# Who stores the row maxima, and where GpSimd takes the root, in a two-layer transformer kernel

**Profile.** The page is one execution under the profiler, slowest core; times in us unless marked ns, Lnnn a source line. Parts: engine busy times, 40 slices in busy tenths (PEclk is TensorE's granted clock), DMA queues, the critical chain, the costliest instruction groups (busy, mean ns, idle before and its releaser), DMA issues. The chain is left out here.

```text
span 1697.8 us, 29362 instructions
## 1 busy us (share of the span) xinstructions
PE 1241.4 (73%) x8698; PEld 840.4 (50%) x8806; DVE 1096.1 (65%) x3541; ACT 829.3 (49%) x1646; POOL 564.8 (33%) x658
## 2 busy tenths in 40 slices
PE   1549778877999484799823579888899643899970
PEld 0226445545565473688611235444455442788760
DVE  4647656656771667576537688877876356676772
ACT  1126445544556274676611256655666403676750
POOL 4101211211100542776146451110110254776076
PEclk9869889989999597899965789999999855999985
DMA  4713223223210201588714231212220112788322
GB/s 107 115 40 95 66 67 106 65 80 94 79 54 3 62 13 50 149 243 221 178 53 99 61 84 47 55 37 50 59 60 5 44 32 66 195 258 217 127 68 76
DMA packets 104819, 152.02 MB, mean 90 GB/s; under 512 B 24790, under 2 KB 78614, under 8 KB 101398
## 3 DMA queue, kind: packets, MB, share of 16 engines
q1 hardware_dynamic: 94684, 129.76, 27.7%
q0 software_dynamic: 9984, 20.47, 6.6%
HBM read 108.38 MB, written 41.80 MB: 88 GB/s over the span
## 5 line engine op out<-in xcount | busy, mean ns | idle before, releaser
L785 DVE CUSTOM_DVE_ANT_0 a_row_ps<-a_row_ps,a_rowbias 128x512 f32<-128x512 f32 (+3 forms) x512 | 234.9, 521 | 84.5 <-remote 46.4
L785 DVE CUSTOM_DVE_ANT_0 m_row_ps<-m_row_ps,m_rowmask 128x512 f32<-128x512 f32 (+3 forms) x512 | 234.6, 522 | 60.0 <-PE m_row_ps L562 36.5
L679 ACT ACTIVATE a_prob<-a_col_ps 128x512 f32<-128x512 f32 (+1 forms) x384 | 177.6, 527 | 89.3 <-PE a_col_ps L581 89.1
L679 ACT ACTIVATE m_prob<-m_col_ps 128x512 f32<-128x512 f32 (+1 forms) x384 | 174.3, 533 | 70.4 <-PE m_col_ps L581 70.1
L562 PE MATMUL a_row_ps<-a_ks,a_qs 128*128 128x384 bf16 (+3 forms) x488 | 107.9, 324 | 91.2 <-DVE a_rowmax L785 68.7
L562 PE MATMUL m_row_ps<-m_ks,m_qs 128*128 128x384 bf16 (+3 forms) x496 | 119.4, 323 | 69.7 <-DVE m_rowmax L785 43.6
L1545 DVE TENSOR_TENSOR f_hl<-f_hid,f_hh 128x512 fp32r<-128x512 f32 x124 | 88.0, 732 | 71.7 <-ACT f_hh L1358 70.1
L576 PE MATMUL a_col_ps<-a_qs,a_ks 128*128 128x256 bf16 (+3 forms) x475 | 119.5, 296 | 20.1 <-DMA a_qs<-maxima 20.0
L581 PE MATMUL a_col_ps<-a_keyhigh,identb 128*128 128x240 bf16 (+1 forms) x512 | 123.1, 255 | 8.4 <-issue 5.8
L576 PE MATMUL m_col_ps<-m_qs,m_ks 128*128 128x384 bf16 (+3 forms) x481 | 110.8, 305 | 19.3 <-DMA m_qs<-maxima 17.4
L562 PEld LDWEIGHTS a_row_ps<-a_ks,a_qs 128*128 128x128 bf16 x512 | 47.2, 101 | 144.8 <-DVE a_rowmax L785 105.8
(11 more groups left out here) (381 smaller groups left out, 3162.3 us busy)
## 6 DMA issues: line engine op xcount, KB each, us to landing
f_w<-w_halves SPq DMA_DIRECT2D x46, 512.0 KB, 5.2
g_w<-w_halves SPq DMA_DIRECT2D x46, 512.0 KB, 5.0
w_halves<-a_pair SPq DMA_DIRECT2D x18, 512.0 KB, 3.9
qk_parts<-a_qkp SPq DMA_DIRECT2D x48, 128.0 KB, 2.3
qk_parts<-m_qkp SPq DMA_DIRECT2D x48, 128.0 KB, 2.3
y_rows<-f_yrow SPq DMA_DIRECT2D x23, 256.0 KB, 4.9
y_rows<-g_yrow SPq DMA_DIRECT2D x23, 256.0 KB, 5.0
a_pair<-in_whole SPq DMA_DIRECT2D x18, 256.0 KB, 2.6
```

Source lines behind the costliest of these rows:

```text
L679: nc.scalar.activation(prob[PBUF[h]][:, SEQ * i:SEQ * i + width], col_ps[i][:, 0:width], ACT.Exp).then_inc(s["exp_done"], 1)
L785: ins = nc.vector.tensor_tensor_reduce(row_ps[i][:, col:col + width], row_ps[i][:, col:col + width], bias, 1.0, MASK, ALU.add, ALU.max, ro ...
```

**Timings so far.**

| what | value |
|---|---|
| time, median of 3 runs | 1703.04 us (1701.33 to 1708.47) |
| profiled execution, its own time | 1699.57 us |
| its span | 1697.8 us |
| TensorE (PE) busy | 1241.4 us, 73% |
| VectorE (DVE) busy | 1096.1 us, 65% |
| ScalarE (ACT) busy | 829.3 us, 49% |
| GpSimd (POOL) busy | 564.8 us, 33% |
| layer `a`, first to last maxima load (L412) | issued at 107.9 to 518.6 us |
| layer `m`, first to last maxima load (L412) | issued at 954.6 to 1311.6 us |
| L412 for the first half of heads, layer `a`, steps -1 to 2 | 107.93, 155.95, 216.04, 277.83 us |
| one maxima store on its queue (L409) | 0.29 us to issue |

**Task.**

```
x = x + attention_a(layernorm(x))   # T5 relative bias, causal
x = x + ffn(layernorm(x))           # 8 experts, top 2, and a shared one
x = x + attention_b(layernorm(x))   # causal, no relative bias
x = x + ffn(layernorm(x))           # the same weights again

attention: q, k, v = heads(xn @ Wq + bq), ...      # 16 heads of 8
           attn = softmax(q @ k.T (+ bias), causal) ; out = attn @ v ; out @ Wo + bo
x: (8, 512, 128) f32, all weights f32
```

**Patch.**

`load_max` on SyncE no longer issues the store of `mT`; ScalarE issues it on its own queue right after its copy, once the copy has signalled its end. SyncE waits for the store and issues the load. On GpSimd, in steps 1 to 5 of layer `a`, the split of the last tile of the step before moves from ahead of the root to behind it; in step 6, which has no root, it stays at the front.

```diff
--- before.py
+++ after.py
@@ -405,9 +405,6 @@
 
             def load_max(number, par, half, stored):
 
-                sp.wait_ge(s["work_read"], number + 1)
-                sp.dma_start(maxima[half], mT[:]).then_inc(s["m_stored"], 16)
-
                 sp.wait_ge(s["m_stored"], stored)
                 sp.dma_start(qs[par][MROW:MROW + 3, HH * half:HH * (half + 1), :],
                              maxima[half].rearrange("(a h) q -> a h q", a=3)).then_inc(s["m_loaded"], 16)
@@ -478,7 +475,7 @@
         @block.gpsimd
         def _(pool):
             def step(b, like, base):
-                if whole is not None and 1 <= like < NB - 1:
+                if whole is not None and like == NB - 2:
                     split_weights(b * SPLITS - 1)
                 if like == -2:
                     gather_rows(0, 0, 2)
@@ -495,6 +492,8 @@
                         nc.gpsimd.tensor_scalar(bias_qs[:], bias_q[:], scale, None, ALU.mult).then_inc(s["bq_scaled"], 1)
 
                         nc.gpsimd.memset(qs[0][:].bitcast(F32), 0.0).then_inc(s["q_set"], 1)
+                    if whole is not None and 1 <= like:
+                        split_weights(b * SPLITS - 1)
                     if like <= -1:
                         gather_rows(like + 3, 0, 1)
                     if like == 0:
@@ -702,7 +701,10 @@
                     if not (isinstance(n, int) and n == 0 and arg == 0):
 
                         act.wait_ge(s["m_stored"], n * 32 + 16 * arg)
-                    ins = nc.scalar.copy(mT[:], work[0:3 * HH, :].bitcast(BF16)[:, 0:SEQ])
+                    nc.scalar.copy(mT[:], work[0:3 * HH, :].bitcast(BF16)[:, 0:SEQ]).then_inc(s["work_read"], 1)
+                    act.wait_ge(s["work_read"], number + 1)
+                    act.dma_start(maxima[arg], mT[:]).then_inc(s["m_stored"], 16)
+                    return
                 else:
                     ins = nc.scalar.copy(ctxT[:], work[:])
                 ins.then_inc(s["work_read"], 1)
```

**Outcome.** The kernel now needs 3.8% less time.

The changed kernel takes 1638.47 us (median of 4 runs, 1637.46 to 1645.70) against 1704.87 us before (4 runs on the same chips, 1701.33 to 1708.47): ratio 0.962, 95% interval 0.9584 to 0.9656, so 59 to 71 us faster. The profiled span went from 1697.8 to 1635.5 us.

What follows compares the result with a forecast made beforehand. The prediction took the first attention layer to be held up by GpSimd splitting a late weight tile before the root. 1703 - 52 (root) - 5 (store) = 1646 us, plus 3 us slack: 1649 us, range 1637 to 1668 us.

Steps and rivals of the forecast that it cites:

- main term: First attention layer, steps 1 to 5: root first removes VectorE's 46.5 us wait and 5 x 1.2 us of slow matmuls, about 52 us.
- The terms of the store: Mostly second-layer waits and both layers' first maxima loads: earlier store gains, less ScalarE's cost, net about -5 us.
- The clock: First attention layer, after each stall: the same 32 TensorE matmuls take 3.59 us, later 2.36 us; 5 x 1.2 us to gain.
- The split behind the root causes no new wait: GpSimd: the split moves back about 1.3 us; the rest of q is due only near slot 6, so no new wait.
- The load of the maxima stays behind the half loads on SyncE's queue: First-load waits of 19.2 and 10.5 us keep most of their length, losing only 1.5 to 2 us each.
- the short waits in the second layer: Second attention layer: the shorter waits, 17.4 less 10.5 us, may lose 3 to 4 us.
- 2 us of cost on ScalarE: ScalarE pays 32 issues of about 0.3 us and as many waits for its own copy; charged 2 us as half idle.
- slack that would turn into other waits of TensorE: Whole kernel: 3 us added to the summed time of 1646 us for slack becoming other TensorE waits.
- The strongest way to a slower end: Late split delays rest of q and half stores, ScalarE's waits delay exponentials: 1713 us; chance of slower 0.02.

**Why the prediction was right, point by point.**

The forecast was 1649 us (1637 to 1668), 54 us faster; measured were 1638.47 us, 66 us faster, just inside the range, 1.5 us from its low end. The cause of the gain was named rightly and its main term was right to the microsecond. The terms of the store were 9 us too small together, so that the total still fell inside the range is in part luck.

- **The main cause: GpSimd waited for a weight tile with the root behind it.** GpSimd takes its work in program order; it waited for the load of a weight tile that it had to split, and the root of the next LayerNorm, for which VectorE and then TensorE waited, stood behind that split. The forecast was that five stalls of VectorE on GpSimd's root, 46.5 us in all, would go, and that 5 x 1.2 us of slow matmuls after them would go too: 52 us. Right: the first attention layer became 52.0 us shorter (434.4 to 382.4 us between its first and last exponential), and that is the main part of the 62.3 us between the two profiled spans. With only the root moved ahead of the split, and the stores left on SyncE, the kernel took 1649.49 us against 1707.46 us, ratio 0.9648 where the full change has 0.962, and that layer took 381.8 us. With the order left alone and only the tile's load moved ahead of the q and k loads for heads 8 to 15, VectorE's wait fell to 16.3 us and the kernel to 1672.06 us, because SyncE could issue the load 2.6 us and not 9.8 us after the store that frees the tile's buffer. So about two thirds of the wait came from that late load. The remaining 16.3 us go only when the root stands ahead of the split.
- **The clock.** The forecast took 1.2 us a step from one group of matmuls that ran 3.59 us after a stall and 2.36 us otherwise. Right in size: the layer's 52.0 us less VectorE's 46.5 us leave 5.5 us, 1.1 us a step, and the 1024 matmuls of this kind in the layer were busy for 82.4 us before and 76.0 us after, 1.3 us a step. That all of the 5.5 us is the clock is not shown; it is what the subtraction leaves. Before, TensorE stood idle for 8.9 to 10.6 us in four of these steps and 4.7 us in the fifth; in the 1.6 us behind such a stall its clock was granted at 0.50, the lower of its two levels, 1.2 GHz, and over the whole steps at 0.89 to 0.94. Now it is busy for 47.4 of 49 us in four of them and the clock reads 1.00 there, the upper level, 2.4 GHz. The Trainium skill, page "TensorE: Matmul & The Clock Gate", section "Part 1: The HAM clock gate", says that the gate is set by how busy the array has been of late; the trace agrees, with 1.00 at 97% busy against 0.89 to 0.94 with the stalls.
- **The split behind the root causes no new wait.** Right: GpSimd finishes it and is idle another 5.11 us before its next task, the last part of q's split into bf16 parts, is due.
- **The load of the maxima stays behind the half loads on SyncE's queue.** The forecast was that the waits for this load at the two layers' starts keep most of their length. Right: they shrank only from 19.22 to 16.26 us and from 10.50 to 8.79 us, 3.0 and 1.7 us, where 1.5 to 2 us each had been forecast.
- **The store's net of 5 us was too small.** Forecast were 3 to 4 us for the two starts, 3 to 4 us for the short waits in the second layer and 2 us of cost on ScalarE, and then 3 us were taken off for slack that would turn into other waits of TensorE. Measured: the two starts gave 3.0 and 1.7 us of wait; the short waits fell from 6.9 to 2.6 us, and the second layer, where only the store acts, became 6.5 us shorter (7.7 us with the store alone moved), so some 2 us more than its waits for the maxima; and neither the cost nor the slack shows. ScalarE does pay: the next exponential starts 0.94 to 1.03 us after the copy's start in layer `a` where it was 0.47 to 0.53 us, about 0.5 us each and some 16 us for all 32 (an estimate from the copies of that layer), but ScalarE is busy for only half the span. What part of it reaches the time was not measured apart; it is small enough for the store alone to make the kernel 24 us faster. With the measured terms the sum is -52.0 - 2.6 - 1.7 - 6.5 = -63 us, against -62.3 us between the two profiled spans and -66.4 us between the medians.
- **The parts don't quite add.** By the medians, moving the store alone brought 24 us of 1707 (ratio 0.9866, 0.9813 to 0.9919) and the root alone 58 us, together 82 us where the full change has 66 us. By the stages of the profiles it is less: 15.6 and 50.5 us, together 66 us, against 61.1 us for the same stages with the full change. The 5 us between these can be seen in the first layer: while the stalls are there an earlier store also brings the weight tile, VectorE's wait for the root falls from 46.5 to 39.6 us and the layer by 4.8 us; with the root first the layer is as long with the store moved (382.4 us) as without (381.8 us). That fits TensorE setting the pace there, since it is 96 to 97% busy in the steady steps of either. The rest of the difference between the medians lies just within what the intervals allow. How much the store is worth in the full change is left open: 5 us by the two ratios, 11 us by the stages (2.6 + 1.7 + 6.5).
- **The strongest way to a slower end** (the split late for the rest of q, and ScalarE's waits delaying the exponentials, 1713 us) didn't come. In the profile before, GpSimd stood idle for 14.27 us ahead of the rest of q in the step that was read, of which 5.11 us are left, and ScalarE was idle for half the span.

**What to carry to other kernels.**

When an engine works in program order, look at what it waits for just ahead of a short result that others need: 2 us of background work cost some 10 us a step here, because the load of its input had to wait for a store that lay behind other transfers on the queue. Put the short result first, or the load earlier; here the first took away all of the wait and the second about two thirds. When such a stall is removed, look at what the other engines have left: here VectorE's whole wait came back as time, with about 1 us a step more, and TensorE then was 97% busy.

**What the runs showed of the hardware.**

- **A queue of its own hardly lets a small store pass.** These are ScalarE's issue of the store for heads 0 to 7 in step 1 of layer `a` of the changed kernel, and SyncE's load that waits for it to land; then the same two in the kernel before, both on SyncE.

```profile
195.89 0.30 ACTq L706 DMA_DIRECT2D maxima<-a_mT  x1
...
201.59 0.23 SPq L409 DMA_DIRECT2D a_qs<-maxima  x1
...
208.78 0.29 SPq L409 DMA_DIRECT2D maxima<-a_mT  x1
...
216.04 0.23 SPq L412 DMA_DIRECT2D a_qs<-maxima  x1
```

The 24 KB take 5.7 us on ScalarE's queue, and took 7.3 us on SyncE's own, behind half loads of 0.8 MB; over steps 1 to 5 it is 5.7 to 6.3 us against 7.2 to 7.7 us. Where no half loads are in flight the same store takes 1.4 us on either queue (176.89 to 178.29 us after, 190.00 to 191.40 us before). The Trainium skill, page "DMA: Bandwidth & Descriptors", section "Queues, rings and completion order", says that SyncE's and ScalarE's queues are rings on the same 16 DMA engines, which take turns between them; the trace agrees in that most of the delay, 4.3 of 5.9 us, stays.
- **At the turn of the loop an engine stands still for some 4 to 6 us.** Between the second and third steady step of layer `a`, where the hardware loop starts its second pass, the changed kernel has this row:

```profile
259.52 0.39 PE L575 MATMUL a_col_ps<-a_qs,a_ks 128*128 128x512 bf16 x1 [4.21 <-issue]
```

"issue" says that no wait in the profile explains it. All five kernels have such a gap of 3.7 to 5.2 us on TensorE there. Before, it was partly hidden: VectorE's wait for the root in that step was 5.44 us and not 9 to 11 us. Now it shows, as a step 5 to 6 us longer than its neighbours (root to root 55.5 us against 49.5 and 50.7 us). At the same place in layer `m` of the changed kernel it is VectorE that stands idle:

```profile
1057.68 0.70 DVE L787 CUSTOM_DVE_ANT_0 m_row_ps<-m_row_ps,m_rowmask 128x512 f32<-128x512 f32 x1 [3.92 <-issue]
```

It stands idle for another 2.39 us just after that, TensorE waits 3.62 us for it, and this step is again 5 us longer than its neighbours (51.7 us against 47.1 and 46.7 us). What the engines do in these gaps was not tried.
